# Row statistics and normalisation of the first pass moved to ScalarE, its halves transposed by one DMA, six buffers of x, edge targets worked out in the second pass

## The chip, the cores and the metric

The kernel runs on one core of one Trainium2 chip. The metric is the time of one execution on the device in microseconds (us); the comparison is with the median of three runs of the kernel before, 1136.44 us (1134.23 to 1141.07).

## The reference, cut to what matters

One graph layer on x of 10000 rows by 512, with 2500 edges, float32. The first part needs the normalised rows xn twice: in a product with a 512x512 weight for the graph convolution (h), and in a product with W_in for an attention over learned slices (q and k), whose sums over all rows are needed before any row can be finished.

```python
xn = _layernorm(x, axis=-1)                      # (x - mean) / sqrt(var + eps), row by row
h = xn @ W
msg = h[src] * norm[:, None]
out = segment_sum(msg, dst, num_segments=N) + b  # edges and self loops
x_mid = (xn @ W_in + b_in).reshape(...)          # 8 heads of 64
q = softmax(x_mid @ Wq, axis=-1)                 # over 32 slices
k = softmax(x_mid @ Wk, axis=-2)                 # over all 10000 rows
qkv = einsum(q, einsum(k, x_mid @ Wv))
x = x + out + qkv @ W_out + b_out
x = x + ffn(_layernorm(x))                       # 8 experts, best two, two layer norms
```

## The kernel before, in words

The rows are cut into 79 tiles of 128 (the last has 16). Five stages follow each other, each with a barrier: `prepare` (weights folded and cut into two float16 halves, degrees of the graph), `first_pass` (normalise every tile, h, q and k logits), `second_pass` (the softmax of k over all rows, its product with xn, and the edges: gather rows of h, sum those with one target, add to `y_table` in memory), `fold`, and `third_pass` (attention, experts, output).

In a pass each engine runs its own program. `over_tiles(eng, unroll, stages)` writes it: for each tile s, the steps of the list in the order written, each on tile s plus its own offset. So `(1, norm), (-2, totals)` means that on its way past tile t the engine normalises tile t+1 and then sums tile t-2. Engines only meet at semaphores; within one engine an instruction that waits holds up all behind it. SP's list sets the order of the DMAs in the same way.

First pass, tile t, before: SP loads x into one of 4 buffers three tiles ahead (`load`), DVE makes mean and variance (`statistics`, `aggregate`), POOL the reciprocal root (`rstd`), DVE the normalised row xn (`norm`), ACT its upper float16 half (`high_half`), DVE the lower (`low_half`). PE transposes both halves, 8 blocks of 128x128, into PSUM (`transposes`), and ACT copies them to xT (`transposed`). PE then makes 12 products of 512 columns for h (`h_product`) and 12 for q and k (`qk_product`). ACT, DVE and POOL finish q (a softmax over 32) and k, ACT scales h (`h_rows`), DVE adds the self loop into the x buffer (`self_loop`), and SP stores the halves (x16_table), h and that buffer (`y_table`); the buffer is free for the next x when this last store has landed. Every fourth tile carries one tile of 128 edges, for which DVE works out where each edge is to be added (`find_earlier` to `keep_target`: an edge whose target stands earlier in its tile goes to a spare row).

Second pass, tile t, before: SP loads the halves of tile t+7, DVE subtracts the maximum of k (`less_max`, three tiles ahead) and makes the lower half (`low_k`, one ahead), ACT the exponential and the upper half, PE the products. For every fourth tile SP loads a row of targets (`load_targets`), DVE compares (`same_target`), PE sums the gathered rows, POOL adds them to `y_table` by an indirect DMA (`scatter`).

Of the kernel before, what the change touches and what calls it, by code (L numbers as in the profile page):

```python
# [28 lines left out]
ALU = mybir.AluOpType  # L29
ACT = mybir.ActivationFunctionType  # L30
AX = mybir.AxisListType
# [148 lines left out]
def prepare(nc, keep, f, src, dst, W_gnn, W_in, b_in, Wq, Wk, dinv_table, y_table):  # L180

    with ExitStack() as st:
# [36 lines left out]
        (filled, ident_ok, earlier_ok, iota_ok, pool_own, peaks_ok, peak_all_ok, deg_ok, dinv_ok, dve_own,  # L219
# [3 lines left out]
                "filled", "ident_ok", "earlier_ok", "iota_ok", "pool_own", "peaks_ok", "peak_all_ok", "deg_ok",  # L223
# [3 lines left out]
        with nc.Block() as block:  # L227
            @block.gpsimd
            def _(pool):
                own = Chain(pool, pool_own)  # L230
                own.do(nc.gpsimd.memset(keep.ident[:], 0.0))
                own.do(nc.gpsimd.memset(keep.earlier[:], 1.0))
# [11 lines left out]
                nc.gpsimd.affine_select(out=keep.earlier[:], in_=keep.earlier[:], compare_op=ALU.is_gt,  # L244
                                        fill=0.0, base=0, pattern=[[-1, P]], channel_multiplier=1
                                        ).then_inc(earlier_ok, 1)
# [175 lines left out]
def first_pass(nc, keep, f, x, dst, x16_table, h_table, y_table, dinv_table):  # L422


    with ExitStack() as st:
        m = Mem(nc, st, st)
        X, R = 4, 2
        xb = m.sb("a_x", [P, X, D])
        xn = m.sb("a_xn", [P, D])
        x16 = m.sb("a_x16", [P, R, 2, D], F16)  # L430
        xT = m.sb("a_xT", [P, R, 2, D], F16)
        hb = m.sb("a_h", [P, R, D])
        qb = m.sb("a_q", [P, X, QC])
        bias = keep.g[:, 0, :]
        stats = m.sb("a_stats", [P, R, 6])
        mv = m.sb("a_mv", [P, R, 2])
        var = m.sb("a_var", [P, R, 1])
        rs = m.sb("a_rs", [P, X])
        top = m.sb("a_top", [P, R, HEADS])
# [3 lines left out]
        ps_x = m.ps("ap_x", [P, R, 2, D], F16)  # L443
# [6 lines left out]
        h_out = m.sems("a_h_out", R)  # L450
        x16_out = m.sems("a_x16_out", R)
        (stats_ok, mv_ok, var_ok, rstd_ok, xn_ok, x_hi_ok, x_lo_ok, xT_ps, xT_ok, qk_ps, h_ps, k_ok, kmax_ok,
# [3 lines left out]
                "stats_ok", "mv_ok", "var_ok", "rstd_ok", "xn_ok", "x_hi_ok", "x_lo_ok", "xT_ps", "xT_ok",  # L456
# [4 lines left out]
        dstrow = keep.g[:, 1, P:2 * P].bitcast(I32)  # L461
        before = keep.g[:, 1, 2 * P:2 * P + P // 2].bitcast(F16)
        prev = m.sb("a_prev", [P, 1])
        move = m.sb("a_move", [P, 1])
        dstrow_in, before_ok, prev_ok, moved_ok, target_ok = (
            m.sem("a_" + n) for n in ("dstrow_in", "before_ok", "prev_ok", "moved_ok", "target_ok"))
# [6 lines left out]
        with nc.Block() as block:  # L473
            @block.sync
            def _(sp):
# [6 lines left out]
                def store(t):  # L482
                    r = t.rows()
                    sp.wait_ge(h_ok, t.n + 1)
                    sp.dma_start(h_table[bass.ds(t.n * P, r), :], hb[0:r, t.slot(R), :]
                                 ).then_inc(h_out[t.slot(R)], 16)
# [10 lines left out]
                def load_targets(t):  # L497
                    if t.base % X == 0:
                        load_target_row(sp, t.uses(X), dst, dstrow, dstrow_in, t.base >= X, before_ok,
                                        t.j is None and t.base // X == ETILES - 1)  # L500

                over_tiles(sp, X, [(3, load), (1, load_targets), (1, store_halves), (0, store)])
                for q in range(X):
                    sp.wait_ge(y_out[q], 16 * len(range(q, TILES, X)))
                for q in range(R):
                    sp.wait_ge(h_out[q], 16 * len(range(q, TILES, R)))
# [3 lines left out]
            def _(pool):  # L510
                def rstd(t):
                    b = t.slot(R)
                    pool.wait_ge(mv_ok, t.n + 1)
                    stand_alone(pool)
                    nc.gpsimd.tensor_scalar(var[:, b], mv[:, b, 1:2], EPS, ACT_SCALE ** -2, ALU.add, ALU.mult  # L515
                                            ).then_inc(var_ok, 1)
# [1313 lines left out]
```

## Time and profile before

| what | value |
|---|---|
| median of 3 runs | 1136.44 us (1134.23 to 1141.07) |
| profiled execution, its own time | 1137.46 us |
| span in the profile, first to last instruction | 1135.6 us |
| mean granted TensorE clock | 0.966 |
| busy: PE, DVE, ACT, POOL | 1028.7, 876.1, 620.7, 552.8 us |
| moved by DMA | 163.69 MB, mean 144 GB/s |

The first pass takes the span from about 41 to 521 us, the second to about 690 us, the third the rest from about 712 us. The time of the profiled execution lies 1.9 us above its span and 1.0 us above the median. Busy shares are means over stages with different limits, so the rows below are taken stage by stage.

### The profile page before, as it was taken

To read this page: it belongs to the slowest core of one execution; us is meant where nothing else is said; L and a number is where in the kernel's file an instruction comes from. 1 tells how busy PE (TensorE), PEld (TensorE's weight loads), DVE (VectorE), ACT (ScalarE), POOL (GpSimd) and SP (SyncE) were. 2 spreads that over 40 slices of the span, in tenths; PEclk is the share of its full clock that TensorE was granted. 3 is DMA by queue.
4 is the path that set the end of the run, shared out by engine and by line. 5 is a ranking of instruction groups with operands and counts; after the bars stand their busy time and mean duration, and the time that the engine had idled before them with its cause. 6 is when DMAs were issued, how large, how long until landed. Compare 5 with 4: busy or idle time off the path is not lost. (4 is left out here: it accounts for less than half of the span.)

```text
span 1135.6 us, 23910 instructions
## 1 busy us (share of the span) xinstructions
PE 1028.7 (91%) x6213; PEld 582.3 (51%) x6213; DVE 876.1 (77%) x2367; ACT 620.7 (55%) x1289; POOL 552.8 (49%) x983
## 2 busy tenths in 40 slices
PE   4199999999999999995999966899999999999983
PEld 3055555555555555552444433466666666666651
DVE  4579889898898988884445427458989988998987
ACT  2255444455454445543455523577777777777762
POOL 4033332333333333332444431368878887887893
PEclk9599999999999999997999988899999999999998
DMA  3245555555555555543988883213333333333112
GB/s 85 57 172 182 178 181 185 177 186 187 184 176 185 179 178 188 187 148 120 233 235 236 229 160 112 84 57 103 105 103 111 105 110 104 111 111 102 67 63 88
DMA packets 105451, 163.69 MB, mean 144 GB/s; under 512 B 23626, under 2 KB 28793, under 8 KB 105393
## 3 DMA queue, kind: packets, MB, share of 16 engines
q1 hardware_dynamic: 94704, 152.49, 41.8%
q0 software_dynamic: 5120, 10.50, 4.4%
q10 hardware_dynamic: 5568, 0.02, 0.3%
q8 instruction: 24, 0.39, 0.2%
q14 instruction: 35, 0.28, 0.1%
HBM read 75.41 MB, written 87.47 MB: 143 GB/s over the span
## 5 line engine op out<-in xcount | busy, mean ns | idle before, releaser
L747 PE MATMUL ap_h<-w_hi,a_xT 128*128 128x512 f16 x632 | 189.3, 381 | 1.1 <-ACT a_xT L712 1.1
L769 PE MATMUL ap_qk<-w_hi,a_xT 128*128 128x512 f16 x632 | 188.0, 379 | 0.0
L722 ACT ACTIVATE qT_hi<-ap_q 128x256 f32 (+1 forms) x79 | 30.3, 383 | 185.7 <-PE ap_q L781 185.7
L524 POOL TENSOR_TENSOR a_q<-a_q,a_total 128x256 f32<-128x256 f32 x79 | 48.4, 613 | 167.0 <-DVE a_total L625 167.0
L747 PE MATMUL ap_h<-w_lo,a_xT 128*128 128x512 f16 x316 | 120.4, 381 | 0.0
L769 PE MATMUL ap_qk<-w_lo,a_xT 128*128 128x512 f16 x316 | 119.8, 379 | 0.0
L1470 PE MATMUL cp_z<-k_logits 128*128 128x264 f16 x948 | 119.5, 276 | 0.0
L1501 PE MATMUL cp_o<-k_logits 128*128 128x512 f16 x474 | 115.2, 379 | 0.0
L1449 PE MATMUL cp_a<-k_logits,qT_hi 128*128 128x512 f16 x316 | 107.9, 385 | 7.2 <-PEq L1119 7.2
L1743 POOL TENSOR_TENSOR k_logits<-k_logits 128x512 f32<-128x512 f32 x79 | 108.4, 1373 | 1.6 <-ACT c_x L1590 1.5
L999 PE MATMUL bp_g<-b_x,b_k_hi 128*128 128x512 f16 (+1 forms) x316 | 95.9, 385 | 11.3 <-DVE b_k_lo L920 11.3
L747 PEld LDWEIGHTS ap_h<-w_hi,a_xT 128*128 128x128 f16 x632 | 62.0, 98 | 76.5 <-ACT a_xT L712 1.4
L1470 PEld LDWEIGHTS cp_z<-k_logits 128*128 128x128 f16 x948 | 92.7, 98 | 13.6
L681 DVE SCALAR_TENSOR_TENSOR a_x<-a_h,dinv,a_x 128x512 f32<-128x512 f32 x79 | 59.3, 751 | 44.1 <-ACT a_h L731 43.8
L515 POOL TENSOR_SCALAR a_var<-a_mv 128x1 f32<-128x1 f32 x79 | 17.2, 217 | 149.1 <-DVE a_mv L573 130.5
L769 PEld LDWEIGHTS ap_qk<-w_hi,a_xT 128*128 128x128 f16 x632 | 58.5, 98 | 56.0
L712 ACT ACTIVATE a_xT<-ap_x 128x1024 f16<-128x1024 f16 x79 | 80.8, 1022 | 1.9 <-PE ap_x L759 1.9
L1568 DVE SCALAR_TENSOR_TENSOR c_x<-c_x,c_mean,k_logits 128x512 f32<-128x512 f32 x79 | 80.3, 1017 | 1.8 <-POOL c_mean L1730 1.8
L705 ACT ACTIVATE a_x<-a_xn 128x512 f16<-128x512 f32 x79 | 49.7, 630 | 54.2 <-DVE a_xn L560 54.2
L920 DVE TENSOR_TENSOR b_k_lo<-b_k,b_k_hi 128x256 f16<-128x256 f32 (+1 forms) x79 | 33.4, 424 | 57.3 <-ACT b_k_hi L959 57.0
L1516 DVE SCALAR_TENSOR_TENSOR k_logits<-cp_a,m_unscale,c_y 128x512 f32<-128x512 f32 x79 | 59.2, 749 | 15.3 <-PE cp_a L1449 7.3
L1501 PEld LDWEIGHTS cp_o<-k_logits 128*128 128x128 f16 x474 | 46.4, 98 | 47.4
(264 smaller groups left out, 2509.0 us busy)
## 6 DMA issues: line engine op xcount, KB each, us to landing
a_x<-in_x SPq DMA_DIRECT2D x78, 256.0 KB, 2.8
x_table<-a_x SPq DMA_DIRECT2D x78, 256.0 KB, 3.0
h_table<-a_h SPq DMA_DIRECT2D x78, 256.0 KB, 2.1
y_table<-a_x SPq DMA_DIRECT2D x78, 256.0 KB, 2.0
b_x<-x_table SPq DMA_DIRECT2D x78, 256.0 KB, 3.9
c_y<-y_table SPq DMA_DIRECT2D x78, 256.0 KB, 2.7
out_x<-k_logits SPq DMA_DIRECT2D x78, 256.0 KB, 2.0
k_logits<-in_L_mix_W_in SPq DMA_DIRECT2D x2, 1024.0 KB, 7.0
```

Of the source, the lines that this page charges most:

```text
L681: nc.vector.scalar_tensor_tensor(xb[:, t.slot(X), :], hb[:, t.slot(R), :], keep.dinv[:, bass.ds(t.n, 1)], xb[:, t.slot(X), :], ALU.mult, A ...
L705: nc.scalar.activation(x16[:, b, 0, :], xn[:], ACT.Copy).then_inc(x_hi_ok, 1)
L712: nc.scalar.activation(xT[:, b], ps_x[:, b], ACT.Copy).then_inc(xT_ok, 1)
L747: last = nc.tensor.matmul(ps_h[:, b, :], xT[:, b, half, k * P:(k + 1) * P], ws[:, k, D:2 * D], start=(k == 0 and n == 0), stop=(k == KD - ...
L769: last = nc.tensor.matmul(ps_qk[:, b, :], xT[:, b, half, k * P:(k + 1) * P], ws[:, k, 0:D], start=(k == 0 and n == 0), stop=(k == KD - 1 a ...
L999: last = nc.tensor.matmul(ps_g[:, c, :], ks[:, cols], part, start=(t.j is None and t.base == 0 and n == 0), stop=(t.j is None and t.base = ...
L1449: last = nc.tensor.matmul(ps_a[:, b, :], qs[:, t.n, c * P:(c + 1) * P], ms[:, c, :], start=(c == 0 and n == 0), stop=(c == 1 and n == 2))
L1470: last = nc.tensor.matmul(ps_z[:, 0:ZC], xs[:, b, k * P:(k + 1) * P], ws[:, k, :], start=False, stop=(k == KD - 1 and n == 2))
L1501: last = nc.tensor.matmul(ps_o[:, b, :], hs[:, b, c * P:(c + 1) * P], ws[:, c, :], start=False, stop=(c == 1 and n == 2))
L1516: nc.vector.scalar_tensor_tensor(x1[:, q, :], ps_a[:, b, :], f.m_unscale[:], yb[:, t.slot(Y), :], ALU.mult, ALU.add, accum_out=sum1[:, q:q ...
L1568: nc.vector.scalar_tensor_tensor(x2[:, q, :], x2[:, q, :], mean2[:, q:q + 1], f.gain[:], ALU.subtract, ALU.mult).then_inc(sem["gained_ok"], 1)
L1743: nc.gpsimd.tensor_tensor(x1[:, q, :], x1[:, q, :], f.offset[:], ALU.add).then_inc(sem["offset_ok"], 1)
```

## The change

In the first pass ACT now adds up each row of x (`total_x`) and the squares of its deviations (`square_x`), four tiles ahead; POOL makes from these the reciprocal root and a shift (`rstd`, three ahead); and ACT writes xn and its upper half straight from x with that scale and shift (`halve`, two ahead). The statistics and `norm` leave DVE. PE's transposes and ACT's copy out of PSUM are gone: SP issues one transposing DMA per tile (`transpose`), 128x1024 float16 to eight blocks of 128x128. x has 6 buffers and is loaded five tiles ahead; h has 1 buffer instead of 2, q 3 instead of 4. Loops repeat 12 tiles instead of 4. The five steps for the targets of the edges move from the first pass to the second with their constant.

```diff
@@ first_pass, SP @@
+                def transpose(t):
+                    b = t.slot(R)
+                    sp.wait_ge(x_lo_ok, t.n + 1)
+                    stand_alone(sp)
+                    if t.base >= R:
+                        sp.wait_ge(qk_ps, t.n + 1 - R)
+                    stand_alone(sp)
+                    sp.dma_start_transpose(xT[:, b].rearrange("p a (k n) -> p (a k) n", k=KD),
+                                           x16[:, b].rearrange("p a n -> p (a n)")).then_inc(xT_in[b], 16)
...
-                over_tiles(sp, X, [(3, load), (1, load_targets), (1, store_halves), (0, store)])
+                over_tiles(sp, U, [(1, transpose), (5, load), (2, store_halves), (0, store)])
@@ POOL @@
+                    nc.gpsimd.tensor_scalar(shift[:, q:q + 1], sums[:, q:q + 1], rs[:, q:q + 1], -1.0 / D, ALU.mult,
+                                            ALU.mult).then_inc(shift_ok, 1)
...
-                over_tiles(pool, X, [(-2, normalise_q), (2, rstd), (0, gather_dinv), (0, keep_dinv)])
+                over_tiles(pool, U, [(-2, normalise_q), (3, rstd), (0, gather_dinv), (0, keep_dinv)])
@@ DVE @@
-                over_tiles(dve, X, [(1, norm), (-2, totals), (0, find_earlier), (-1, bias_q), (1, low_half),
-                                    (-2, reciprocals), (-1, bias_k), (0, distance_to_spare), (-1, row_max),
-                                    (2, statistics), (0, distance_if_before), (-1, less_max), (-1, column_max),
-                                    (0, target_or_spare), (2, aggregate), (0, self_loop), (0, keep_target),
+                over_tiles(dve, U, [(-1, bias_q), (-1, bias_k), (-1, row_max), (-1, less_max), (2, low_half),
+                                    (-2, totals), (-2, reciprocals), (-1, column_max), (0, self_loop),
                                     (-3, low_q)])
@@ ACT @@
+                def total_x(t):
...
+                    nc.scalar.activation(square[:], xb[:, q, :], ACT.Identity, accum_out=sums[:, q:q + 1]
+                                         ).then_inc(sums_ok, 1)
+
+                def square_x(t):
+                    q = t.slot(X)
+                    act.wait_ge(sums_ok, t.n + 1)
+                    nc.scalar.activation(square[:], xb[:, q, :], ACT.Square, bias=sums[:, q:q + 1],
+                                         scale=-float(D), accum_out=ssq[:, q:q + 1]).then_inc(ssq_ok, 1)
+
+                def halve(t):
+                    b, q = t.slot(R), t.slot(X)
+                    act.wait_ge(shift_ok, t.n + 1)
+                    if t.base >= 1:
+                        act.wait_ge(x_lo_ok, t.n)
+                    nc.scalar.activation(xn, xb[:, q, :], ACT.Identity, bias=shift[:, q:q + 1],
+                                         scale=rs[:, q:q + 1]).then_inc(xn_ok, 1)
                     if t.base >= R:
-                        act.wait_ge(xT_ps, t.n + 1 - R)
+                        act.wait_ge(xT_in[b], 16 * t.uses(R))
                         act.wait_ge(x16_out[b], 16 * t.uses(R))
...
+                    nc.scalar.activation(x16[:, b, 0, :], xb[:, q, :], ACT.Identity, bias=shift[:, q:q + 1],
+                                         scale=rs[:, q:q + 1]).then_inc(x_hi_ok, 1)
...
-                over_tiles(act, X, [(1, high_half), (-3, high_q), (0, h_rows), (1, transposed), (-1, exponent)])
+                over_tiles(act, U, [(2, halve), (-1, exponent), (4, total_x), (0, h_rows), (-3, high_q), (4, square_x)])
@@ PE @@
-                    pe.wait_ge(xT_ok, t.n + 1)
+                    pe.wait_ge(xT_in[b], 16 * (t.uses(R) + 1))
...
-                over_tiles(pe, X, [(0, h_product), (-3, q_transposes), (1, transposes), (0, qk_product)])
+                over_tiles(pe, U, [(0, h_product), (-3, q_transposes), (0, qk_product)])
@@ second_pass, DVE @@
-                over_tiles(dve, X, [(3, less_max), (1, low_k), (2, same_target)])
...
+                dve.wait_ge(earlier_ok, 2)
+                over_tiles(dve, X, [(3, less_max), (1, low_k), (2, same_target), (2, find_earlier),
+                                    (1, distance_to_spare), (1, distance_if_before), (0, target_or_spare),
+                                    (0, keep_target)])
```

SP, first pass, around one tile in the opening tiles. The names are those of buffers: a_x is x (and, stored to y_table, the x buffer with the self loop), a_x16 the two halves, a_xT the transposed halves. Before:

```order
L480 DMA a_x<-in_x 128x512 [waits a_y_out1]
L494 DMA x16_table<-a_x16 128x1024 [waits a_x_lo_ok]
L485 DMA h_table<-a_h 128x512 [waits a_h_ok]
L488 DMA y_table<-a_x 128x512 [waits a_y_ok]
L480 DMA a_x<-in_x 128x512 [waits a_y_out2]
```

After:

```order
L489 DMA_TRANSPOSE a_xT<-a_x16 128x8x128 [waits a_x_lo_ok,a_qk_ps]
L472 DMA a_x<-in_x 128x512 [waits a_y_out1]
L495 DMA x16_table<-a_x16 128x1024 [waits a_x_lo_ok]
L477 DMA h_table<-a_h 128x512 [waits a_h_ok]
L479 DMA y_table<-a_x 128x512 [waits a_y_ok]
L489 DMA_TRANSPOSE a_xT<-a_x16 128x8x128 [waits a_x_lo_ok,a_qk_ps]
```

One DMA more per tile stands ahead of the load, and it waits until PE is through with the tile two before (a_qk_ps).

ACT, first pass, one tile. Before (L705 upper half, L722 upper half of q, L731 h, L712 the copy out of PSUM, L717 the exponential of q):

```order
L705 ACTIVATE a_x16<-a_xn 128x512 [waits a_x16_out0,a_xT_ps,a_xn_ok]
L722 ACTIVATE qT_hi<-ap_q 128x256 [waits a_q_ps]
L731 ACTIVATE a_h<-ap_h,hcoef 128x512 [waits a_y_ok,a_h_out1,a_h_ps]
L712 ACTIVATE a_xT<-ap_x 128x1024 [waits a_qk_ps,a_xT_ps]
L717 ACTIVATE a_q<-a_q,unscale 128x256 [waits a_less_ok]
```

After (L655 writes xn, which has the name g; L660 the upper half, L641 and L647 the two sums):

```order
L655 ACTIVATE g<-a_x,a_shift,a_rs 128x512 [waits a_x_lo_ok,a_shift_ok]
L660 ACTIVATE a_x16<-a_x,a_shift,a_rs 128x512 [waits a_x16_out1,a_xT_in1]
L666 ACTIVATE a_q<-a_q,unscale 128x256 [waits a_less_ok]
L641 ACTIVATE a_square,a_sums<-a_x 128x512 [waits a_shift_ok,a_ssq_ok,a_x_in1]
L680 ACTIVATE a_h<-ap_h,hcoef 128x512 [waits a_y_ok,a_h_out,a_h_ps]
L671 ACTIVATE qT_hi<-ap_q 128x256 [waits a_q_ps]
L647 ACTIVATE a_square,a_ssq<-a_x,a_sums 128x512 [waits a_sums_ok]
```

The copy is gone, four instructions on x of 128x512 stand where one on xn stood, and four of the seven (L655, L666, L680, L671) wait for POOL, DVE or PE.

DVE, second pass, around a tile with edges, after; before, the rows L892, L901, L903 and L912 were not there and the rest stood in the same order:

```order
L873 TENSOR_TENSOR b_k_lo<-b_k,b_k_hi 128x256 [waits b_g_ps,b_k_hi_ok]
L883 TENSOR_SCALAR b_same<-b_dstrow,dst_f 128x128 [waits b_sum_ps,b_dstrow_in]
L892 SCALAR_TENSOR_TENSOR b_before,b_prev<-b_dstrow,dst_f,b_earlier 128x128 [waits b_moved_ok]
L864 TENSOR_TENSOR b_k<-k_logits,b_kmax_all 128x256 [waits b_k_lo_ok]
L873 TENSOR_TENSOR b_k_lo<-b_k,b_k_hi 128x256 [waits b_g_ps,b_k_hi_ok]
L901 TENSOR_SCALAR b_prev<-b_prev,padding 128x1 [waits b_before_ok]
L903 TENSOR_SCALAR b_move<-spare,dst_f 128x1
L912 TENSOR_TENSOR b_move<-b_move,b_prev 128x1 [waits b_moved_ok,b_prev_ok]
```

The longest of the moved steps (L892) now stands between the comparison that waits for the row of targets and the next lower half of k, for which PE waits.

## Rows read from the trace of the kernel before

**Rows 1.** Stretches: busy us of PE, PEld, DVE, ACT, POOL; clock; DMA share; GB/s

```profile
60.00:520.00 460.00, 456.99 (x2651) 237.44 (x2648) 408.47 (x1148) 227.22 (x390) 148.00 (x290) 1.00 0.53 178
520.00:690.00 170.00, 145.76 (x888) 72.66 (x889) 71.75 (x202) 74.18 (x183) 66.14 (x86) 0.92 0.84 220
```

**Rows 2.** Timeline of one tile of the first pass: start, length, engine, line

```profile
204.24 0.59 PE L769 MATMUL ap_qk<-w_hi,a_xT 128*128 128x512 f16 x2
...
205.22 0.33 SPq L485 DMA_DIRECT2D h_table<-a_h  x1
...
209.42 0.38 PE L781 MATMUL ap_q<-ident,a_q 128*128 128x128 f32 x2
...
209.64 0.61 PE L759 MATMUL ap_x<-ident,a_x 128*128 128x128 f16 x8
...
210.09 0.59 PE L769 MATMUL ap_qk<-w_hi,a_xT 128*128 128x512 f16 x2
```

**Rows 3.** DMA queues (packets, MB, share of 16 engines), issues (count, KB, median us to landing)

```profile
q1 hardware_dynamic: 94704, 152.49, 41.8%
...
q10 hardware_dynamic: 5568, 0.02, 0.3%
...
x_table<-a_x SPq DMA_DIRECT2D x78, 256.0 KB, 3.0
...
y_table<-a_x SPq DMA_DIRECT2D x78, 256.0 KB, 2.0
...
y_table<-b_msg,b_dst_at POOLq DMA_INDIRECT x20, 6.3
...
x_table<-a_x SPq DMA_DIRECT2D x1, 32.0 KB, 1.8
```

**Rows 4.** Groups, first pass, 70 to 515 us: busy, mean ns, idle before

```profile
L712 ACT ACTIVATE a_xT<-ap_x 128x1024 f16<-128x1024 f16 x76 | 77.7, 1023 | 0.0
...
L731 ACT ACTIVATE a_h<-ap_h,hcoef 128x512 f32<-128x512 f32 x77 | 52.6, 683 | 1.7 <-PE ap_h L747 1.7
...
L705 ACT ACTIVATE a_x<-a_xn 128x512 f16<-128x512 f32 x75 | 47.2, 630 | 41.4 <-DVE a_xn L560 41.4
...
L560 DVE TENSOR_SCALAR a_xn<-a_x,a_mv,a_rs 128x512 f32<-128x512 f32 x75 | 40.5, 540 | 2.6 <-POOL a_rs L518 1.7
...
L717 ACT ACTIVATE a_q<-a_q,unscale 128x256 f32<-128x256 f32 x77 | 39.6, 515 | 0.0
...
L722 ACT ACTIVATE qT_hi<-ap_q 128x256 f32 x68 | 26.1, 383 | 163.2 <-PE ap_q L781 163.2
...
L515 POOL TENSOR_SCALAR a_var<-a_mv 128x1 f32<-128x1 f32 x75 | 16.0, 213 | 119.2 <-DVE a_mv L573 119.2
...
L641 DVE SCALAR_TENSOR_TENSOR g<-g,dst_f 128x128 f16<-128x128 int32 x19 | 6.5, 343 | 0.1
...
L651 DVE TENSOR_SCALAR a_prev<-a_prev,padding 128x1 f32<-128x1 f32 x19 | 3.9, 204 | 0.0
...
L641 DVE DVE_READ_ACCUMULATOR g<-g,dst_f 128x1 f32 x19 | 1.6, 82 | 0.0
```

**Rows 5.** Groups of ACT in the third pass, 712 to 1136 us

```profile
L1590 ACT ACTIVATE c_x<-k_logits,c_shift,c_rs 128x512 f32<-128x512 f32 x79 | 63.2, 800 | 1.9 <-POOL c_shift L1668 1.8
L1598 ACT ACTIVATE k_logits<-k_logits,c_sum 128x512 f16<-128x512 f32 x79 | 56.9, 721 | 12.3 <-DVE k_logits L1516 12.1
...
L1598 ACT ACTIVATION_READ_ACCUMULATOR k_logits<-k_logits,c_sum 128x1 f32 x79 | 14.8, 187 | 0.0
```

**Rows 6.** Timeline of the opening of the first pass

```profile
50.87 0.69 DVE L578 TENSOR_TENSOR a_x<-a_xn,a_x 128x512 f16<-128x512 f32 x1 [0.69 <-ACT a_x L705]
...
53.77 1.04 PE L747 MATMUL ap_h<-w_hi,a_xT 128*128 128x512 f16 x2 [1.12 <-ACT a_xT L712]
```

**Rows 7.** Waits in the second pass, 545 to 690 us: total, times, longest

```profile
DVE b_same L930 <- DMA b_dstrow<-in_dst: 15.1, 12, 2.2
...
PEld bp_g L999 <- DVE b_k_lo L920: 6.1, 14, 1.0
```

More of the change, by code:

```diff
@@ L749, in h_product @@
                     last.then_inc(h_ps, 1)
-                def transposes(t):
-                    b = t.slot(R)
-                    pe.wait_ge(x_lo_ok, t.n + 1)
-                    if t.base >= R:
-                        pe.wait_ge(xT_ok, t.n + 1 - R)
-                    for half in range(2):
-                        for k in range(KD):
-                            cols = slice(k * P, (k + 1) * P)
-                            last = nc.tensor.transpose(ps_x[:, b, half, cols], x16[:, b, half, cols], f.ident16[:])
-                    last.then_inc(xT_ps, 1)
                 def qk_product(t):
@@ L805, in second_pass @@
         dstrow = m.sb("b_dstrow", [P, P], I32)
+        earlier = m.sb("b_earlier", [P, P])
+        before = m.sb("b_before", [P, P], F16)
+        prev = m.sb("b_prev", [P, 1])
+        move = m.sb("b_move", [P, 1])
         same = m.sb("b_same", [P, R, P])
@@ L822, in second_pass @@
                 "g_ok", "rk_ok", "src_at_ok", "dst_at_ok", "filled", "g_ready"))
+        earlier_ok, before_ok, prev_ok, moved_ok, target_ok = (
+            m.sem("b_" + n) for n in ("earlier_ok", "before_ok", "prev_ok", "moved_ok", "target_ok"))
         def has_edges(t):
@@ L856, in _ @@
                 nc.gpsimd.memset(ones[:], 1.0).then_inc(ones_ok, 1)
+                nc.gpsimd.memset(earlier[:], 1.0).then_inc(earlier_ok, 1)
+                pool.wait_ge(earlier_ok, 1)
+                nc.gpsimd.affine_select(out=earlier[:], in_=earlier[:], compare_op=ALU.is_gt,
+                                        fill=0.0, base=0, pattern=[[-1, P]], channel_multiplier=1
+                                        ).then_inc(earlier_ok, 1)
                 def gather(t):
@@ new lines, in distance_to_spare @@
+                def distance_to_spare(t):
+                    if not has_edges(t):
+                        return
+                    j = etile(t)
+                    dve.wait_ge(before_ok, j + 1)
+                    nc.vector.tensor_scalar(prev[:], prev[:], keep.padding[:, bass.ds(j, 1)], 0.0, ALU.add,
+                                            ALU.is_gt).then_inc(prev_ok, 1)
+                    nc.vector.tensor_scalar(move[:], keep.spare[:], keep.dstf[:, bass.ds(j, 1)], None,
+                                            ALU.subtract).then_inc(moved_ok, 1)
@@ L1780, in program @@
         keep.g = m.sb("g", [P, 2, D])
-        keep.earlier = keep.g[:, 1, 0:P]
         f.ident16 = m.sb("ident16", [P, P], F16)
```

207 lines of the change are left out of this document (86 added, 121 removed).

## The prediction

> **What bounds the kernel now.** I read the busy time by stretches first, to see which engine each pass hangs on. From 60 to 520 us PE is busy for 456.99 of 460.00 us at a granted clock of 1.00 (2.4 GHz), DVE for 408.47, ACT for 227.22, POOL for 148.00, and the DMA share is 0.53 [rows 1]. So the first pass goes as fast as PE's own list; work taken from any other engine there gives nothing. The timeline of one tile shows that list: products for q and k begin at 204.24 and again at 210.09, a period of 5.85 us; the transposes of q begin at 209.42, those of the halves at 209.64, and at 210.09 the next products stand [rows 2]. The 8 transposes thus take 0.45 us of PE's time in every tile (their 0.61 us overlap what follows), and nothing there waits. From 520 to 690 us no engine has the whole time: PE 145.76 of 170 us at 0.92, DMA share 0.84 [rows 1]; here the waits must be read. The third pass has no edit.
>
> **The change, part by part.**
>
> *Transposes off PE.* 79 tiles x 0.45 us = 35.5 us off the path, and the period falls from 5.85 to 5.40 us, if everything else keeps that pace.
>
> *The transposing DMA.* No row shows one. Let L be the time from the moment that PE is through with tile t-1 (the wait on a_qk_ps) until the transposed halves of tile t+1 have landed. xT has two buffers, so L runs beside the products of tile t, 5.40 us, and costs nothing while it is shorter. Beyond that, two periods hold L and one tile's products: period = (L + 5.40)/2. Bounds for L: below, the 2.0 us in which a store of the same 256 KB lands; above, among rows of that size, the 6.3 us of the indirect add; far above, if every float16 went alone: 5568 packets take 0.3% of 16 engines' span, 0.003 x 1135.6 x 16 / 5568 = 9.8 ns of one engine each, so 131072 elements take 131072 x 9.8 / 16 ns = 80 us [rows 3]. I take 4: the nearest row is the store of the same halves out of the same buffer, 3.0 us [rows 3], and the y_table store issued just ahead stands in its queue for part of its 2.0.
>
> VectorE: DVE Perf Modes in the Trainium skill (section The three transpose paths) gives 1309 ns for one 128x128 block by DMA against 390 ns on TensorE, which speaks against this change; Advanced Engine Details and Errata in the Trainium skill (section X-Bar Transpose (TRN2)) says that such DMAs are as fast as regular ones. No run here shows either. By the second L would be about 3 and the sum below stands; the first is the third rival.
>
> Bandwidth: the main queue moves 152.49 MB in 41.8% of the span, 3.11 us per MB, so 0.82 us for 256 KB [rows 3]. Four such transfers per tile, 3.3 us, leave 2.1 us of 5.40: the transposition may cost 2.5 times a plain transfer before the DMA engines bind. SP's issue of a DMA takes 0.33 us [rows 2]; four leave it 4 us per tile to issue the transposition. Behind it on SP stand the next x (five tiles early, so with cover), the halves' store, h and y; while it waits for a_qk_ps nothing of theirs is due.
>
> *ACT.* It loses the copy out of PSUM, 1.02 us, and the 0.63 us upper half [rows 4]. It gets two activations from x with scale and shift, 0.63 us as the old upper half [rows 4] or 0.80 as the same form in the third pass [rows 5], and two with a sum, 0.72 + 0.19 each [rows 5]. With h, the exponential and q's upper half (0.68, 0.52, 0.38) [rows 4] that is 4.66 to 5.00 us per tile, under 5.40: hidden, with 0.4 to 0.7 us spare. It is also a list with four handovers, which is the first rival.
>
> *DVE and POOL.* DVE loses norm (0.54 us [rows 4]), the statistics and the edge steps, which shortens nothing. POOL gets one more small instruction, 0.21 us [rows 4], beside 148 busy of 460 us [rows 1]: nothing; uncovered it would cost 79 x 0.21 = 17 us.
>
> *Single h buffer.* ACT may write h of tile t only when h of t-1 has landed. h's products end in mid tile, plus 0.68 us for ACT, 0.33 for the issue and the 2.0 of such a store: 3 us, against 5.40 until the next write. No cost.
>
> *Filling the pass.* The lower half of tile 0 begins at 50.87 and takes 0.69, and h's products begin at 53.77 [rows 6]: 2.2 us for transposes and copy, replaced by L = 4. Two activations on ACT (1.26 to 1.60) replace norm and upper half (0.54 + 0.63), and POOL's shift adds 0.2 to 0.3. Together +2.4 us (bounds +0.2 at L = 2, +5 at L = 6.3).
>
> *Edge steps in the second pass.* 20 edge tiles. DVE waits 12 times for the row of targets, and PE's weight loads wait 14 times, 6.1 us, for the lower half that DVE makes after it [rows 7]. The search for earlier targets, 0.34 + 0.08 us [rows 4], now stands between. I charge it where PE has no lead: 12 x 0.43 = 5 us. Bounds: 0, since DVE is busy for only 71.75 of 170 us [rows 1] and works ahead; and 20 x (0.43 + 5 x 0.20) = 28 us, if each of the six steps (the later five at the 0.20 us of one of them [rows 4]) lay on the path, which four buffers of k forbid. SP's new wait on that step comes well after the wait it already has on the comparison: nothing. Two fewer POOL instructions in the first stage: nothing, POOL waits for others there.
>
> *Sum.* The profiled execution took 1137.46 us, of which the span is 1135.6. 1137.46 - 35.5 + 2.4 + 5 = 1109.4; the profiled run lies 1.0 above the median of 1136.44, so 1108 us.
>
> **The rivals.**
>
> *ACT takes PE's place, no change to speak of.* ACT's 5.00 us plus its handovers can pass 5.40. For: now its upper half alone waits 41.4 us in 75 tiles, 0.55 us each [rows 4], and 5.00 + 0.55 = 5.55; against: it then had spare time to wait in, and the new list puts other work between each result and its use. At 5.70 the gain is 79 x 0.15 = 12 us, less 7.4: 1137.5 - 12 + 7.4 - 1 = 1132 us. It decides from 5.40 of ACT per tile.
>
> *The transposition lands too late, slower.* Place: PE's wait for xT before h's products. At L = 6.8 (the 6.3 of the indirect add and an issue) the period is (6.8 + 5.4)/2 = 6.10: 79 x 0.25 = 20 us more, fill +5, second pass +5: 1166 us. The balance tips at L = 6.05 (period 5.73, -10, with fill and second pass against it). For: it cannot start before PE frees xT, and h's and y's stores share its queue; against: every plain 256 KB row of SP's queue lands in 2.0 to 3.0 us [rows 3].
>
> *The DMA does not do in one go what it says.* If its eight blocks go one after another, each at the 1.8 us of the 32 KB row [rows 3], L = 14.4, period 9.9, +320 us and some 18 for fill and edges: 1475 us. For: the source is cut in eight 128x128 blocks; against: one instruction feeds 16 engines. With 1.31 us per block, the figure of VectorE: DVE Perf Modes in the Trainium skill (section The three transpose paths), an estimate of L is 10.5 and of the time about 1313 us.
>
> **How the numbers follow.** PE-bound at 5.40: 0.56, predicted 1108 us. ACT-bound: 0.12. Late landing: 0.18. Block by block or worse: 0.08. The remaining 0.06: the second pass dearer than 5 us, or the pass shorter than I see. The range begins at 1100 (no cost for edges, L = 2: 1137.5 - 35.5 + 0.2 - 1 = 1101) and reaches into the late landing, to L = 7.2 (period 6.30, 1137.5 + 36 + 6 + 5 - 1 = 1183): 1185. About 0.08 of late landings, the 0.08 and 0.02 below lie outside. Within 1%, 1125 to 1148 us, is about what a measurement of this kernel cannot tell from no change. Faster by over 1%: the forecast and 0.02 of the rest, 0.58. Within: 0.13, the ACT rival and a few mild late landings. Slower: 0.29.
>
> **What the profile after would show.** Right: no transposes of the halves on PE, first-pass period near 5.40 with PE busy over 98% at clock 1.00, ACT busy about 4.7 to 5.0 us per tile, the DMA share near 0.75, the transposition landing under 5 us after its issue. Wrong: PE idle before h's products, released by the DMA into a_xT (late landing; its length gives L), or ACT without idle time and PE waiting for it (ACT rival); the DMA share near 1 (bandwidth). The second pass should run 0 to 10 us longer, with more waits of PE for the lower half of k; if it is longer by 20, the edge steps are mis-sized. A lower granted clock in the first pass would add to any of the slower cases.

## The result and the profile after

The changed kernel takes 1125.06 us (median of 4 runs, 1118.58 to 1127.42) against 1135.76 us of the kernel before beside it: ratio 0.989, 95% interval 0.9865 to 0.9914 (the ratio is taken over all the executions, so it is not exactly the quotient of the two medians). By the medians that is 10.7 us faster; 28 were forecast. The profiled execution took 1126.08 us, with a span of 1124.2.

The stretches of [rows 1] again, after the change:

```profile
60.00:520.00 460.00, 436.43 (x2057) 202.68 (x2054) 328.15 (x794) 331.27 (x692) 181.83 (x370) 0.99 0.84 223
520.00:690.00 170.00, 149.78 (x892) 73.64 (x893) 96.06 (x368) 80.00 (x189) 66.35 (x82) 0.93 0.79 210
```

PE is no longer busy throughout, and the DMA share has gone from 0.53 to 0.84. The timeline of SP's queue (SPq) and of the first h product of a tile, where [rows 2] showed PE's list without a gap:

```profile
213.06 0.60 PE L696 MATMUL ap_h<-w_hi,a_xT 128*128 128x512 f16 x2
...
213.63 0.43 SPq L479 DMA_DIRECT2D y_table<-a_x  x1
...
214.22 1.41 SPq L489 DMA_TRANSPOSE a_xT<-a_x  x1
...
217.93 0.36 SPq L472 DMA_DIRECT2D a_x<-in_x  x1
...
218.25 0.38 PE L707 MATMUL ap_qk<-w_lo,a_xT 128*128 128x512 f16 x1
...
218.47 0.34 SPq L495 DMA_DIRECT2D x_table<-a_x  x1
...
218.91 0.60 PE L696 MATMUL ap_h<-w_hi,a_xT 128*128 128x512 f16 x2 [0.28 <-DMA a_xT<-a_x]
218.99 0.33 SPq L477 DMA_DIRECT2D h_table<-a_h  x1
...
219.42 0.43 SPq L479 DMA_DIRECT2D y_table<-a_x  x1
...
220.01 1.54 SPq L489 DMA_TRANSPOSE a_xT<-a_x  x1
...
224.34 0.36 SPq L472 DMA_DIRECT2D a_x<-in_x  x1
...
225.27 0.60 PE L696 MATMUL ap_h<-w_hi,a_xT 128*128 128x512 f16 x2 [0.79 <-DMA a_xT<-a_x]
```

PE begins tile after tile at 213.06, 218.91 and 225.27, periods of 5.85 and 6.36, and the last two of these products stood 0.28 and 0.79 us for the transposed halves. PE frees the buffer with its last q and k product, at 218.25 + 0.38 = 218.63; SP issues the transposition into it 1.4 us later, at 220.01, because it comes round late: the load of x had stood behind the transposition before until 217.93 (and stands again until 224.34). What SP waits for from 80 to 480 us (total, times, longest), and what PE waits for there:

```profile
SPq L472 <- DMA y_table<-a_x: 105.1, 65, 2.7
SPq L104 <- PE ap_qk L707: 10.9, 17, 0.7
```

```profile
PEld ap_h L696 <- issue: 26.9, 39, 1.3
PE ap_h L696 <- DMA a_xT<-a_x: 11.4, 27, 1.3
```

The load reuses the buffer whose store to y_table was issued just ahead of the transposition, so SP waits for that store to land. It waits for PE in 17 tiles only: in the others PE had freed the buffer before SP came. While SP stands, the DMA engines work off what it has issued; when it issues the load, little is left in the queue, and the queue is dry until new packets run (stretches before and after 218.3 us; the last two columns are the DMA share and GB/s):

```profile
213.30:218.20 4.90, 4.90 (x25) 2.39 (x24) 3.52 (x10) 3.40 (x8) 1.92 (x4) 1.00 1.02 261
218.30:218.90 0.60, 0.33 (x2) 0.00 (x0) 0.46 (x2) 0.54 (x1) 0.15 (x2) 1.00 0.00 0
```

In this execution the loss is not spread evenly over the pass. From the fifth tile (81.66 us) to the 24th (184.23) PE begins a tile every 5.40 us, the forecast's period, with the transposing DMA in place; from there to the 76th (483.77) every 5.76 us, and 52 x 0.36 = 19 us is nearly all that the pass lost. The two stretches, with the landings of y and of the transposition in each, and SP's waits in the second:

```profile
80.00:180.00 100.00, 100.00 (x483) 48.06 (x482) 79.36 (x185) 77.10 (x167) 44.37 (x90) 1.00 0.86 241
190.00:460.00 270.00, 260.03 (x1225) 118.95 (x1224) 193.50 (x473) 204.90 (x425) 109.48 (x224) 1.00 0.88 229
```

```profile
y_table<-a_x SPq DMA_DIRECT2D x19, 256.0 KB, 2.9
...
a_xT<-a_x SPq DMA_TRANSPOSE x19, 3.3
```

```profile
y_table<-a_x SPq DMA_DIRECT2D x47, 256.0 KB, 4.1
...
a_xT<-a_x SPq DMA_TRANSPOSE x47, 4.5
```

```profile
SPq L472 <- DMA y_table<-a_x: 85.1, 47, 2.7
```

All 17 waits for PE lie in the first stretch: there SP is ahead of PE. In the second it waits once in every tile for y's landing and for nothing else, so its list is a closed round: y's landing, the load, the halves, h and y, and the transposition when its turn comes. What turned the one state into the other, between about 163 and 184 us, the trace does not show.

The queue and the landings that answer to [rows 3], over the whole run:

```profile
q1 hardware_dynamic: 175248, 171.93, 54.0%
...
a_x<-in_x SPq DMA_DIRECT2D x78, 256.0 KB, 2.9
x_table<-a_x SPq DMA_DIRECT2D x78, 256.0 KB, 2.9
h_table<-a_h SPq DMA_DIRECT2D x78, 256.0 KB, 3.2
y_table<-a_x SPq DMA_DIRECT2D x78, 256.0 KB, 3.9
...
a_xT<-a_x SPq DMA_TRANSPOSE x79, 4.4
```

The main queue's packets took 0.540 x 1124.2 = 607.1 us of 16 engines. To price the transposition alone takes a kernel with the same other transfers; the kernel before has 20 loads of edge targets more. The run with ACT's part alone (below; span 1139.8 us) has them all but the transposition:

```profile
q1 hardware_dynamic: 91824, 151.21, 39.8%
```

That is 0.398 x 1139.8 = 453.6 us. The difference of 153.5, over 79 tiles, is 1.94 us for one transposition on average, 2.4 times the 0.82 of a plain transfer. Its issue holds SP for 1.41 and 1.54 us above, against 0.33 for a store.

Where the span went, from the timelines of both kernels:

| part | before | after | difference | forecast |
|---|---|---|---|---|
| start to first h product | 53.77 | 58.14 | +4.4 | +2.4 |
| first h product to the end of the last q and k products | 462.6 | 447.4 | -15.2 | -35.5 |
| to the first product of the second pass | 5.65 | 6.18 | +0.5 | 0 |
| second pass, to the first transpose of the fold | 159.5 | 158.3 | -1.2 | +5 |
| the rest | 454.1 | 454.2 | +0.1 | 0 |

### The profile page after: what moved, and what is told of

It reads as the page before. It is cut to its first block and busy times, and to the rows that moved or that the text cites. A ratio compares the mean times of both kernels' runs of the same rounds, so it can differ in the third digit from the quotient of the medians.

```text
span 1124.2 us, 22291 instructions
## 1 busy us (share of the span) xinstructions
PE 1001.3 (89%) x5581; PEld 544.3 (48%) x5581; DVE 807.6 (72%) x2130; ACT 732.6 (65%) x1605; POOL 588.0 (52%) x1062
## 5 line engine op out<-in xcount | busy, mean ns | idle before, releaser
L527 POOL TENSOR_TENSOR a_q<-a_q,a_total 128x256 f32<-128x256 f32 x79 | 54.4, 689 | 224.6 <-DVE a_total L608 224.6
L696 PEld LDWEIGHTS ap_h<-w_hi,a_xT 128*128 128x128 f16 x632 | 58.5, 98 | 114.2 <-issue 28.5
L618 DVE SCALAR_TENSOR_TENSOR a_x<-a_h,dinv,a_x 128x512 f32<-128x512 f32 x79 | 61.9, 783 | 71.7 <-ACT a_h L680 70.5
L655 ACT ACTIVATE g<-a_x,a_shift,a_rs 128x512 f32<-128x512 f32 x79 | 64.2, 813 | 43.2 <-POOL a_shift L521 40.7
L707 PEld LDWEIGHTS ap_qk<-w_hi,a_xT 128*128 128x128 f16 x632 | 61.9, 98 | 57.8 <-issue 0.6
L680 ACT ACTIVATE a_h<-ap_h,hcoef 128x512 f32<-128x512 f32 x79 | 53.8, 681 | 38.1 <-DMA h_table<-a_h 28.8
L951 ACT ACTIVATE b_k<-b_k,b_ln_act 128x256 f32<-128x256 f32 (+1 forms) x79 | 39.6, 502 | 49.7 <-DVE b_k L864 49.7
L561 DVE TENSOR_TENSOR a_x<-g,a_x 128x512 f16<-128x512 f32 x79 | 54.3, 688 | 17.0 <-ACT a_x L660 15.7
L569 DVE TENSOR_TENSOR a_q<-ap_qk,g 128x256 f32<-128x256 f32 x79 | 33.5, 424 | 44.5 <-PE ap_qk L707 44.3
```

Source lines behind the costliest of these rows:

```text
L527: nc.gpsimd.tensor_tensor(heads(qb[:, q, :]), heads(qb[:, q, :]), total[:, t.slot(R), :].unsqueeze(2).to_broadcast([P, HEADS, SLICE]), ALU ...
L618: nc.vector.scalar_tensor_tensor(xb[:, t.slot(X), :], hb[:], keep.dinv[:, bass.ds(t.n, 1)], xb[:, t.slot(X), :], ALU.mult, ALU.add).then_i ...
L655: nc.scalar.activation(xn, xb[:, q, :], ACT.Identity, bias=shift[:, q:q + 1], scale=rs[:, q:q + 1]).then_inc(xn_ok, 1)
L696: last = nc.tensor.matmul(ps_h[:, b, :], xT[:, b, half, k * P:(k + 1) * P], ws[:, k, D:2 * D], start=(k == 0 and n == 0), stop=(k == KD - ...
L707: last = nc.tensor.matmul(ps_qk[:, b, :], xT[:, b, half, k * P:(k + 1) * P], ws[:, k, 0:D], start=(k == 0 and n == 0), stop=(k == KD - 1 a ...
```

## The experiments

Theory A: SP's own round sets the pace (y's landing, then load, halves, h and y again). Theory B: the share of the DMA engines. Theory C: ACT's wait for the landing of the single h buffer (28.8 us of 400 in the changed kernel). Theory D: the chain from PE's release of xT over the issue to the landing. The runs that change the transfer put a copy in the transposition's place; no run has these edits beside the transposing DMA itself, so what they say of it is by likeness. The table has for each run the ratio to the kernel before, the length of the first pass as above, and from the stretch 80 to 470 us PE's busy time and the DMA share, then the median landing of the transfer and of y over the whole run.

| kernel | ratio (95%) | first pass | PE of 390 us | DMA share | transfer, y land |
|---|---|---|---|---|---|
| before | 1 | 462.6 | 390.00 | 0.55 | -, 2.0 |
| changed kernel | 0.989 (0.9865-0.9914) | 447.4 | 379.73 | 0.88 | 4.4, 3.9 |
| plain copy | 0.973 (0.9713-0.9747) | 428.9 | 390.00 | 0.69 | 2.3, 2.0 |
| 256-byte pieces | 0.9732 (0.9716-0.9748) | 427.8 | 390.00 | 0.79 | 3.0, 2.0 |
| 128-byte pieces | 0.9803 (0.9783-0.9822) | 431.1 | 387.82 | 0.87 | 3.8, 3.1 |
| same, load later | 0.9753 (0.9728-0.9779) | 428.5 | 389.50 | 0.89 | 4.2, 3.3 |
| same, three xT | 0.9777 (0.9747-0.9807) | 430.9 | 388.89 | 0.88 | 4.2, 3.1 |
| same, two issues | 0.978 (0.9759-0.9801) | 431.9 | 387.15 | 0.88 | 4.0, 3.3 |
| two issues, load later | 0.9783 (0.9755-0.981) | 433.9 | 386.14 | 0.91 | 4.2, 3.3 |
| 64 and 128 bytes | 0.9787 (0.9771-0.9803) | 434.3 | 386.26 | 0.94 | 3.6, 3.2 |
| same, load later | 0.981 (0.9786-0.9834) | 434.5 | 385.79 | 0.97 | 3.9, 3.4 |
| same, two h buffers | 0.9784 (0.9768-0.98) | 433.5 | 385.44 | 0.93 | 3.5, 3.1 |
| 64-byte pieces | 1.0041 (1.0019-1.0064) | 461.1 | 368.99 | 0.97 | 5.2, 3.6 |
| same, load later | 1.0011 (0.9992-1.0029) | 458.8 | 371.28 | 0.96 | 5.1, 3.3 |
| 128-byte pieces, before otherwise | 1.0157 (1.0128-1.0186) | 477.8 | 355.94 | 0.76 | 3.8, 3.4 |
| ACT's part alone | 1.0023 (1.0006-1.004) | 463.8 | 390.00 | 0.52 | -, 2.0 |

### What the transposing itself costs

A copy of the same 256 KB at the same place in SP's list, with the same waits:

```diff
-                    sp.dma_start_transpose(xT[:, b].rearrange("p a (k n) -> p (a k) n", k=KD),
-                                           x16[:, b].rearrange("p a n -> p (a n)")).then_inc(xT_in[b], 16)
+                    sp.dma_start(xT[:, b].rearrange("p a n -> p (a n)"),
+                                 x16[:, b].rearrange("p a n -> p (a n)")).then_inc(xT_in[b], 16)
```

> Leaves out the transposition: a plain copy of the same 256 KB from the halves to the buffer of the transposed halves stands in its place, in the same order and with the same waits. It prices the transposing itself. Theory A: y's landing goes back from 3.9 to 2.0-3.0 us, SP's round to 4 us, PE sets the period at 5.40 and the time is 1103 to 1108 us. Theory B: the DMA share of the first pass falls from 0.84 to about 0.66 (0.84 less 0.86 us of 5.66 and a shorter period), the time the same 1103 to 1108 us; so this run bounds what the transposition costs beyond a copy, and does not tell A from B by its time. Under theory C alone the waits of ACT for h stay at 28 us of 400 and the time within 5 us of 1125.

1104.29 us. PE is busy for all of 390 us and the first pass is 33.7 us shorter than before: the forecast's 35.5 was there to be had. So the 18.5 us between this and the changed kernel's first pass came with the transposing; ACT's list, the single h buffer and the edges are the same in both and by themselves cost nothing here.

Copies in smaller pieces, the blocks of a row in reverse order, `[:, ::-1, :]` on xT split by 128, 64 or 32 elements:

> Leaves out the transposition: in its place stands a copy of the same 256 KB in pieces of 256 bytes (the eight blocks of 128 elements of a row in reverse order), 1024 more packets of 256 bytes per tile, as the changed kernel's own records show. It is meant as a stand-in of the same price as the transposition (1.68 us of all 16 engines per tile by the queue's share, landing 4.4 us). If the price lies in the small packets, the time is 1118 to 1130 us, the DMA share of the first pass 0.80 to 0.86, y's store lands in 3.5 to 4 us and PE waits for the transposed halves, as in the changed kernel. If it lies in the transposing alone, the time is that of the plain copy, 1102 to 1108 us.

> Leaves out the transposition: the same copy in pieces of 128 bytes, 2048 packets per tile, about twice the price of the pieces of 256 bytes. Theory A (SP's loop through y's landing) and theory B (share of the DMA engines) both expect it slower than the pieces of 256 bytes: 1.7 us more of all engines per tile puts the bandwidth alone at 0.84 x 5.66 + 1.7 = 6.4 us per tile, so 79 x 0.75 = 60 us more than the changed kernel, 1170 to 1190 us, DMA share above 0.95; if the price is in the transposing alone, 1105 to 1125 us.

Pieces of 256 bytes, with nearly the transposition's packets (173984 in the main queue), cost nothing over the plain copy: 1105.37 us, as it should be if the price lies in the transposing alone, and not the 1118 to 1130 of a price in the packets. Pieces of 128 bytes missed their 1170 to 1190 too: at 1112.02 us they lie in the 1105 to 1125 given for a price in the transposing alone. Their queue took

```profile
q1 hardware_dynamic: 254880, 171.93, 53.2%
```

which is 0.532 x 1108.3 = 589.6 us, close to the 607.1 after, and the DMA share in the pass is 0.87 to 0.88 in both; yet the first pass is 16.3 us shorter than with the transposition. The packets' time and theory B do not explain the changed kernel.

### SP's list, the h buffer, the xT buffers

The stand-in in two DMAs (upper half in 64 bytes, lower in 128), the same with the load of x later, and with two h buffers:

```diff
-                over_tiles(sp, U, [(1, transpose), (5, load), (2, store_halves), (0, store)])
+                over_tiles(sp, U, [(1, transpose), (2, store_halves), (0, store), (5, load), (0, store_y)])
```

> Leaves out the transposition: in its place two copies of 128 KB, one in pieces of 64 bytes, one in pieces of 128 bytes, 3072 packets per tile. It is a nearer stand-in for the transposition's load on its neighbours than one copy in pieces of 128 bytes, which gave a DMA share of 0.84, as the changed kernel, but y's store landing in 3.1 us instead of 3.9 and SP's issue of 0.6 us instead of 1.24 to 2.29. Two issues are about 1.2 us, and 1024 small packets more cost 0.4 to 0.5 us of all engines (from 50.4% to 53.2% of the span for 80896 packets). Theory A (SP's round: y's landing, then 1.5 us until the next y is issued) and theory B (share of the DMA engines): both expect 1118 to 1135 us, A with y's landing at 3.9 us or above, B with the share at 0.88 or above.

> The same stand-in (transposition left out), and the load of x moved behind the halves' and h's stores in SP's list; the same bytes and packets. Theory A: the two issues that stood between y's landing and the next y run while y lands, so the round falls by 0.7 to 0.9 us per tile and PE sets the pace again: 1104 to 1112 us, 10 us or more under the run without this edit. Theory B: the same time as that run within 4 us. Theory C (single h buffer): up to 5 us less, since h goes out earlier.

> The same stand-in (transposition left out), SP's list as in the changed kernel, and two buffers for h, the second in the place of the normalised row, which goes to PSUM. Theory C (ACT waits for the landing of the store out of the single h buffer, 28.8 us of 400 in the changed kernel): 8 us or more under the run with one buffer. Theory A and theory B: within 3 us of it.

The stand-in was faster than expected and a poor one: its second issue held SP for 2.36 us at 215.28 and 3.38 at 221.23, where the transposition's holds it for 1.40 (median of 79). A share of 0.94 cost 5.4 us over the plain copy's first pass, so theory B fails again at 0.88. The later load gained nothing, against theory A; but in the run without it SP was held in its issues and waited only 4.2 us of 400 for y, so there was little to gain. Two h buffers changed nothing; ACT waited for h's landing only 2.2 us in the run with one, so theory C finds no support here, without a test at the 28.8 us of the changed kernel.

One issue, pieces of 128 bytes, with the load later, or with a third buffer of xT:

> Leaves out the transposition: the copy in pieces of 128 bytes stands in its place, as in the run without this edit (ratio 0.980 to the kernel before, period 5.44 in the middle of the first pass, one issue of 0.6 us). SP's load of x stands behind the halves' and h's stores. In the run with two copies SP was held by issues of 2 to 3.7 us and the edit did nothing; here no issue is long, so this is the test of theory A that that run could not be. Theory A (SP's round through y's landing): ratio 0.973 to 0.976, about 1106 us, SP's wait for y's landing gone from its list. Theory B (share of the DMA engines, 0.84) and theory D (the landing of the transposed halves alone, 3.9 us after an issue that waits for PE): unchanged, 0.979 to 0.982.

> Leaves out the transposition: the same copy in pieces of 128 bytes, with three buffers for its result instead of two (the normalised row goes to PSUM for the room), so that its issue waits for PE's products of three tiles before, not two. SP's list is the changed kernel's. Theory D (a chain from PE's release of the buffer over the issue to the landing, longer than one tile's 5.40 us): the chain gets a tile more of room, ratio 0.973 to 0.976. Theory A: SP's round sets the pace whatever the buffers are, 0.979 to 0.982. Theory B: no change.

The later load takes the ratio from 0.9803 to 0.9753, to the upper end of what theory A gave. But little of that is the first pass. In the profiled executions (spans 1108.3 and 1103.3 us) the edited kernel begins its first h product 1.7 us later (59.10 against 57.39) and ends its last q and k products 0.9 us earlier (487.57 against 488.47); the other 4.1 us lie in the second pass (158.8 and 156.3 us) and after it (454.9 and 453.3), where the two are alike and where the runs with the changed second pass scatter from 155.2 to 160.6 and from 453.3 to 455.2. What it does in the pass, 428.5 us instead of 431.1, fits theory A, and is small. SP's waits from 80 to 470 us, first with the load behind the transfer, then later:

```profile
SPq L472 <- DMA y_table<-a_x: 112.7, 70, 4.1
SPq L104 <- PE ap_qk L707: 27.7, 53, 0.9
...
SPq L495 <- DVE a_x L561: 16.0, 21, 1.8
```

```profile
SPq L498 <- DVE a_x L564: 129.2, 72, 2.0
...
SPq L104 <- PE ap_qk L710: 21.5, 56, 0.7
```

The wait for y is gone, and SP now waits for work to come. A long wait for y is no cost in itself: these 112.7 us are more than the changed kernel's 105.1, and here PE is busy for 387.82 of 390 us, because SP still comes round before PE frees the buffer (it waits 53 times for that). The DMA share rose to 0.89 as the pass became shorter, so theory B fails. The third buffer came out between both expectations, its interval over both: undecided.

The same copy issued as two DMAs (16 and 112 partitions), to hold SP for longer:

> Leaves out the transposition: the copy in pieces of 128 bytes, issued as two DMAs (16 and 112 partitions), so that SP is held for about 1.2 to 1.5 us as by the transposition, with the same bytes and packets as in one DMA (ratio 0.980). If the longer issue on SP makes the rest of the changed kernel's loss (0.989): 0.985 to 0.990. If SP's issue lies beside y's landing, as theory A has it (y lands 3.5 us after its issue, and the copy's issues end 2 us after it): 0.979 to 0.982, and the rest is in how the transposition's packets run, which no stand-in shows.

> The same two issues (transposition left out), with the load of x behind the halves' and h's stores. Theory A: as with one issue, the round through y's landing is gone: 0.974 to 0.978. If SP's own time binds (two issues of 0.6, four of 0.33 to 0.43 and the gaps of 0.1 to 0.2 between them are 3.7 us of 5.40), it does not here: the same. Theory B: 0.979 to 0.982 in both.

The longer issue did nothing (0.978), and with it the later load did nothing either (0.9783): in these pairs theory A's edit made the first pass 2.6 us shorter once, and 0.2 and 2.0 longer twice.

Pieces of 64 bytes, for a larger dose:

> Leaves out the transposition: one copy in pieces of 64 bytes, 4096 packets per tile, about 2.4 us of all 16 engines per tile (94.9 us for 161792 such packets in the run with two copies) beside some 3.3 us for the four plain transfers: 5.7 us per tile at most. Theory A (SP's round through y's landing) expects y's landing above 4 us, a period of 5.7 to 6.2 us and DMA queues idle between rounds: ratio 0.99 to 1.02. Theory B (share of the DMA engines) expects a period of 5.5 to 5.7 us with a share of 0.97 or more: ratio 0.985 to 0.995.

> The same copy in pieces of 64 bytes (transposition left out), with the load of x behind the halves' and h's stores. Theory A: the queues are fed while y lands; the ratio falls by 0.008 or more against the run without this edit, to the bandwidth's own limit (0.98 to 0.985). Theory B: the same ratio as without, within 0.003.

Both run at 5.81 to 5.84 us per tile over the pass with a share of 0.96 to 0.97; the later load is worth 0.003, and the intervals overlap. Without SP's wait for y, it now waits in the issue of the halves' store (2.48 us at 216.18). Here the DMA engines have no spare time, as theory B has it, though at ratios above the 0.985 to 0.995 that it gave; theory A's ratio was met, but not its landing of y above 4 us, its idle queue or its gain of 0.008. The changed kernel, at 0.88 and with stretches at 0.00, is not in this regime.

### Each part of the change alone

The transfer (pieces of 128 bytes) on the kernel before, and ACT's part with PE's transposes and ACT's copy put back (`(1, transposed)` in ACT's list, `(1, transposes)` in PE's):

> One part of the change alone, on the kernel before: PE's transposes of the halves and ACT's copy out of PSUM give way to one DMA per tile, with the transposition left out (the copy in pieces of 128 bytes in its place); statistics and normalisation stay on DVE, four buffers of x, edge targets in the first pass. If the gain comes from PE's 0.45 us per tile alone, this gives the same as the whole change with the same copy, ratio 0.975 to 0.985. If the move to ACT is needed (DVE's 408 busy us of 460 are 5.19 us per tile, and with their waits above 5.40), DVE takes PE's place: 0.99 to 1.01.

> The other part of the change alone, nothing left out: statistics and normalisation on ScalarE, six buffers of x, one of h, edge steps in the second pass, but TensorE's transposes and ScalarE's copy out of PSUM as in the kernel before. TensorE's list is 5.85 us per tile as before, ScalarE's 4.66 to 5.00 us plus the copy's 1.02 is 5.68 to 6.02. If ScalarE's list with its handovers sets the pace: 6.0 to 6.2 us per tile, ratio 1.01 to 1.03. If TensorE's 5.85 still does: 0.998 to 1.005.

The transfer alone is 1.6% slower than before, slower than either expectation; ACT's part alone is no faster, as expected if TensorE's list still sets the pace; both together with the same copy are 2% faster. The waits of the transfer alone, of SP and of PE from 80 to 480 us:

```profile
SPq L104 <- DVE a_x L588: 137.8, 66, 3.6
```

```profile
PEld ap_h L750 <- issue: 62.7, 62, 3.7
PE ap_h L750 <- DMA a_xT<-a_x: 35.6, 48, 3.2
```

SP waits for the lower half, which DVE makes one tile ahead, and PE for the transfer behind it. DVE is busy for 336.48 of 390 us, so it has not taken PE's place as an engine; the halves come too late for a transfer of 3.8 us. Whether an earlier place in DVE's list alone would cure that was not separated. With ACT's part alone PE is busy for 390.00 of 390 us, with the transposes in its list: ACT's copy on top of its new work fits.

### The second pass and the start

Both with the plain copy: the search for earlier targets (L892) made twice, and a small POOL instruction ahead of its first wait in the first pass (`nc.gpsimd.tensor_scalar(warm[:], keep.mhalf[:], 1.0, None, ALU.mult)`):

> Leaves out the transposition (a plain copy in its place, whose run had the ratio 0.973), and makes the search for earlier targets twice per tile of edges in the second pass, 0.43 us more on DVE for each of 20 tiles. The prediction charged the search 5 us, 12 times 0.43. By that: about 5 us more, ratio 0.977 to 0.978, and the second pass 5 us longer. By the trace after, whose second pass was 1.2 us shorter than before: DVE has room there, at most 1.5 us more, ratio 0.972 to 0.975.

> Leaves out the transposition (a plain copy in its place, whose run had the ratio 0.973). POOL runs one small instruction of the kind of its first one in the first pass before it waits for ScalarE's sums. If the 4 to 5 us between the first sum and the first reciprocal root are a start-up of that kind of instruction on POOL, the pass begins 3 to 4 us earlier and the ratio is 0.969 to 0.971; if they are something else, it stays at 0.972 to 0.974.

The second search: 1108.27 us, ratio 0.9757 (0.9733 to 0.9781), second pass 161.5 us. Fifteen other kernels with the changed second pass have 155.2 to 160.6, mean 157.9: some 3.6 us for 20 searches, between the two expectations, at the edge of the scatter and with overlapping ratios. POOL woken: 0.9732 (0.9695 to 0.9769), no change. Its extra instruction itself ran late:

```profile
49.98 0.26 POOL L554 TENSOR_SCALAR a_warm<-mhalf 128x1 f32<-128x1 f32 x1 [19.84 <-issue]
```

It waits for no semaphore, so POOL did not come to it before 49.98, whatever ACT had ready. What holds it is open.

## Why the prediction was wrong, point by point

**The transposing DMA, the step that failed.** It took L at 4 us, under one tile's 5.40, and so free. L runs from the end of PE's products of one tile to the first product of the next tile but one: in the two tiles shown it is 5.88 us (213.03 to 218.91) and 6.64 (218.63 to 225.27), of which 1.2 and 1.4 pass before the issue and 4.7 and 5.3 after it. Two parts of the step were wrong. The landing was taken from the plain store in a quiet queue: the transposition's is 4.4 (median), and y's, in the queue with it, went from 2.0 to 3.9. And "while it waits for a_qk_ps nothing of theirs is due" overlooked that the load, five tiles early in time, waits for a store issued one place ahead in the list; so SP stands for y's landing (105.1 us of 400), not for PE (10.9), and comes late to the transposition. The formula held: from 213.06 to 225.27 two periods are one tile's products (5.57 to their end) and L, 12.21 in all. By it the mean period, 447.4/79 = 5.66 where 5.40 was forecast, means an L of 5.92; the 0.26 over 79 tiles are 20 us. It is the mechanism of the rival "lands too late", in a mild form: its L was 6.8. In the stretch from 80 to 180 us the transposition landed in 3.3 us and cost nothing, so L is no fixed price of the transfer.

**Bandwidth.** The forecast allowed the transposition 2.5 times a plain transfer before the DMA engines bind; it took 2.4, nearer to that bound than to 1, and they did not bind: the queue runs dry within a tile, and for the first 24 tiles PE set the pace at a share of 0.86. The runs with copies bear the bound out: they bind at a share of 0.96, with pieces of 64 bytes.

**What the extra price is.** Shown: the price comes with the transposing (18.5 us of first pass against a plain copy) and only after the first 24 tiles; neither the packets' time at a share of 0.88 nor a longer issue on SP, put on a copy, brings it. In the second stretch SP's round closes on the period: y's issue at 213.63, the load 4.30 later, the next y 1.49 after that, 5.79 in all, against PE's 5.85, with no wait of SP but the one for y. That another order on SP, or a load fewer tiles ahead, would cure it is argued from this and not shown: no run has it beside the transposition, and beside copies the order gained 2.6 us of first pass at most. Why the landings stretch more beside a transposition than beside copies of like packet time, and what starts it, stays open.

**Transposes off PE.** Right: with the plain copy PE was busy throughout and the first pass 33.7 us shorter.

**ACT.** Right: its list holds four works on x, whose mean times are shown with their idle time before them,

```profile
L655 ACT ACTIVATE g<-a_x,a_shift,a_rs 128x512 f32<-128x512 f32 x75 | 61.0, 813 | 38.5 <-POOL a_shift L521 36.0
L660 ACT ACTIVATE a_x<-a_x,a_shift,a_rs 128x512 f16<-128x512 f32 x75 | 60.0, 801 | 2.4 <-DMA a_xT<-a_x 1.9
...
L647 ACT ACTIVATE a_square<-a_x,a_sums 128x512 f16<-128x512 f32 x74 | 53.2, 719 | 0.0
...
L641 ACT ACTIVATE a_square<-a_x 128x512 f16<-128x512 f32 x73 | 45.1, 618 | 1.4 <-DMA a_x<-in_x 0.6
```

and the ACT-bound rival is out: at 5.40 us per tile, in the plain copy's run, ACT was busy for 299.79 of 390 us. That is 4.15 us per tile, under the forecast's 4.66 to 5.00: the sum added up the lengths, and in the trace these instructions overlap (L655 at 218.36 for 0.81 us, L660 already at 219.08).

**Single h buffer.** Taken as free; ACT waited 28.8 us for its store's landing (3.2 us instead of 2.0). No run showed that this cost time, and the trace speaks against it: from 190 to 460 us SP never waited for h or for the row made from it, and PE's weight loads waited for ACT's h in two tiles, 2.3 us in all.

**Filling the pass.** +4.4 for +2.4. The sum has no term for when POOL comes to its first step of the reciprocal root: at 50.66, 1.9 later than before. The two sums on ACT in the place of DVE's statistics, which the working left out, are not shown to be the reason: the second was done at 45.64, 5 us before POOL began, and POOL's extra instruction above ran no earlier than 49.98.

**Edge steps.** Forecast 5 us; the pass became 1.2 shorter, within its scatter. No cost of the first search shows; a second one showed some 3.6.

## What to carry to other kernels

When a transfer takes over an engine's work, write down the queue's own round: which landing each issue waits for, how far ahead in the list that transfer was issued, and what stands behind the wait. A load that is tiles ahead in time has no cover if its buffer is released by a store one place ahead. Price a new transfer by a copy of the same bytes and, apart from it, by what is special in it: here the copy was free and the transposing, after the first 24 tiles, was not. And read a loss over time before giving it to every tile: a mean over the pass hid that the forecast's period held up to the 24th of 79 tiles. Where a difference between two runs is small, see in which stage it lies: most of one of 5 us lay in stages that nobody had edited.

## What the runs showed of the hardware

- One transposing DMA of 256 KB (128x1024 float16) took 1.94 us of all 16 engines on average, landed in 4.4 us (median of 79; 3.3 from 80 to 180 us, 4.5 from 190 to 460) and held SP's issue for 1.24 to 2.29 us (median 1.40); a plain copy of the same bytes landed in 2.3.
- A copy in 1024 pieces of 256 bytes per tile cost no time here over the plain one, pieces of 128 bytes 2 us of first pass, pieces of 64 bytes 32.
- Behind a DMA of 2048 packets of 64 bytes the issue of the next, of 1024 packets of 128 bytes, held SP for 2.36 and 3.38 us; behind 4096 packets of 64 bytes that of a plain store held it for 2.48. Alone the two take 0.60 and 0.33.
